# Second stage: the six MLP pieces of the next pair placed one by one between the key-value and numerator matmuls

## The diff under test

The first piece of the next pair goes ahead of the first key-value group, and the other five go one by one between the groups. The wait for VectorE's last read of the keys (`k_rd.wait(pe, it, 12)`) and the two waits for the next pair's tokens (`split`) move with the first piece. The last piece now stands ahead of the last numerator group, not behind it. The matmuls are the same in number and shape.

```diff
                     keys(it, 1)
 
+                    if more:
+                        k_rd.wait(pe, it, 12)
+                        for u in range(2):
+                            split(it + 1, 0, u)
+                        hidden(it + 1, 0, 0)
                     k_rd.wait(pe, it, 6)
-                    for j in range(2):
-                        key_values(it, 0, j)
+                    key_values(it, 0, 0)
+                    if more:
+                        hidden(it + 1, 0, 1)
+                    key_values(it, 0, 1)
                     k_rd.wait(pe, it, 12)
+                    key_values(it, 1, 0)
+                    if more:
+                        hidden(it + 1, 0, 2)
+                    key_values(it, 1, 1)
+                    if more:
+                        hidden(it + 1, 0, 3)
+                    kv_ok.wait(pe, it, 1)
                     q_ok.wait(pe, it, MT)
-                    for u in range(2):
-                        if more:
-                            split(it + 1, 0, u)
-                    for j in range(2):
-                        key_values(it, 1, j)
-                        if more:
-                            hidden(it + 1, 0, j)
-                    kv_ok.wait(pe, it, 1)
                     for j in range(2):
                         numerators(it, 0, j)
-                        if more:
-                            hidden(it + 1, 0, 2 + j)
+                    if more:
+                        hidden(it + 1, 0, 4)
                     kv_ok.wait(pe, it, 2)
-                    for j in range(2):
-                        numerators(it, 1, j)
-                        if more:
-                            hidden(it + 1, 0, 4 + j)
+                    numerators(it, 1, 0)
+                    if more:
+                        hidden(it + 1, 0, 5)
+                    numerators(it, 1, 1)
```

## What the kernel has to compute

```python
h = gelu(layernorm(x) @ mlp_w1.T + mlp_b1)        # 192 -> 768
x = x + (h @ mlp_w2.T + mlp_b2)                   # 768 -> 192
...
q_p = relu(ratio * q @ proj_mat.T) + EPS          # 12 heads, 64 features each
k_p = relu(ratio * k @ proj_mat.T) + EPS
kv = jnp.einsum('blhm,blhd->bhmd', k_p, v)
k_sum = k_p.sum(axis=1)
num = jnp.einsum('blhm,bhmd->blhd', q_p, kv)
den = jnp.einsum('blhm,bhm->blh', q_p, k_sum)
out = (num / den[..., None]).reshape(B, L, DIM) @ proj_w.T + proj_b
```

## Where the time went without the edit

| | |
|---|---|
| median of three runs | 1008.53 us (1001.79 to 1010.95) |
| the profiled execution | 1002.08 us, its span 1000.2 us |
| mean granted clock of TensorE in it | 0.809 |
| TensorE matmuls busy | 774.2 us (77%) |
| VectorE busy | 553.4 us (55%) |
| ScalarE busy | 395.8 us (40%) |
| GpSimd busy | 370.6 us (37%) |

### One profiled run, no edit

How to read it: one execution, slowest core, us unless ns; L and a number is a source line. 1 busy time by engine, 2 the same in 40 slices (tenths; PEclk the granted TensorE clock), 3 DMA queues, 4 the chain that set the end, 5 groups by cost and what they waited for, 6 DMA issues and landing times. The chain is left out here.

```text
span 1000.2 us, 16491 instructions
## 1 busy us (share of the span) xinstructions
PE 774.2 (77%) x5202; PEld 710.9 (71%) x5203; DVE 553.4 (55%) x1441; ACT 395.8 (40%) x1005; POOL 370.6 (37%) x472
## 2 busy tenths in 40 slices
PE   4667688988887455879769959979757769999990
PEld 2556678888777332869769949969646768898980
DVE  5456758777795443361753574275457563444444
ACT  5213667777777413411411320240135453444440
POOL 7204447565475621501200210120027776544220
PEclk9656978989989755885967678589558899999995
DMA  5693534662621060000100010000045651611116
GB/s 172 205 212 111 126 103 99 156 167 79 152 40 34 1 205 16 2 0 1 49 1 2 16 32 2 1 32 1 16 141 178 214 156 36 187 51 59 49 46 197
DMA packets 56588, 83.68 MB, mean 84 GB/s; under 512 B 11960, under 2 KB 44324, under 8 KB 56528
## 3 DMA queue, kind: packets, MB, share of 16 engines
q1 hardware_dynamic: 49408, 67.81, 24.7%
q0 software_dynamic: 6400, 14.22, 4.4%
q10 hardware_dynamic: 720, 0.89, 0.3%
HBM read 48.01 MB, written 34.71 MB: 83 GB/s over the span
## 5 line engine op out<-in xcount | busy, mean ns | idle before, releaser
L1547 POOL TENSOR_TENSOR b_GLO<-b_G,b_GHI 128x256 fp32r<-128x256 f32 x48 | 35.0, 734 | 196.8 <-ACT b_GHI L1621 196.7
L475 POOL TENSOR_TENSOR a_PL<-a_PF,a_PH 98x240 fp32r<-98x240 f32 x96 | 60.6, 652 | 84.0 <-ACT a_PH L609 58.8
L179 PE MATMUL PS<-c_WG,c_XH 128*128 (+1 forms) x224 | 82.5, 369 | 5.2 <-DVE c_XS L2279 3.9
L2291 DVE TENSOR_TENSOR c_H<-PS,c_SG 128x384 f32<-128x384 f32 x56 | 31.0, 555 | 78.6 <-PE PS L179 74.6
L2429 PE MATMUL PS<-c_WD,c_HH 128*128 (+1 forms) x336 | 65.2, 273 | 10.5 <-DVE c_HL L2284 10.5
L2187 POOL DMA_INDIRECT sc_routed_out<-c_Y,c_ids x40 | 39.1, 977 | 80.5 <-ACT c_Y L2240 76.4
L2429 PEld LDWEIGHTS PS<-c_WD,c_HH 128*128 128x128 f32 x336 | 55.6, 192 | 13.0 <-DVE c_HL L2284 12.2
L734 DVE TENSOR_TENSOR a_PL<-a_PF,a_PH 98x784 fp32r<-98x784 f32 x48 | 55.0, 1146 | 9.3 <-ACT a_PH L609 9.2
L1621 ACT ACTIVATE b_G<-PS,b_b 128x256 f32<-128x256 f32 x48 | 23.9, 499 | 91.4 <-PE PS L179 91.4
L179 PE MATMUL PS<-c_WG,c_XS 128*128 (+1 forms) x224 | 59.8, 349 | 0.0
L179 PEld LDWEIGHTS PS<-c_WG,c_XH 128*128 128x128 f32 x224 | 45.1, 201 | 11.4 <-issue 8.3
(11 more groups left out here) (358 smaller groups left out, 2607.6 us busy)
## 6 DMA issues: line engine op xcount, KB each, us to landing
c_rawg<-in_c_gu SPq DMA_DIRECT2D x18, 384.0 KB, 3.6
a_QA<-sc_rel SPq DMA_DIRECT2D x16, 336.0 KB
c_XT<-sc_sorted SPq DMA_DIRECT2D x56, 96.0 KB
a_QA<-sc_qk SPq DMA_DIRECT2D x16, 288.0 KB
a_KA<-sc_qk SPq DMA_DIRECT2D x16, 288.0 KB
sc_sorted<-z_zeros POOLq DMA_DIRECT2D x4, 960.0 KB, 9.6
sc_qk<-a_QKH SPq DMA_DIRECT2D x4, 768.0 KB, 3.4
sc_qk<-a_QKH SPq DMA_DIRECT2D x8, 384.0 KB, 5.5
```

What stands on the lines that cost most here:

```text
L179: ins = nc.tensor.matmul(out, a, b, start=(n == 0), stop=(n == len(terms) - 1 and not more))
L475: ins = pool.tensor_tensor(PL[0:rows, s % 2, cols], PF[0:rows, s % 2, cols], PH[0:rows, s % 2, cols].bitcast(F32), ALU.subtract)
L1547: pool.tensor_tensor(GLO[:, m, tokens(u)], G[:, k % 4, :], GHI[:, m, tokens(u)].bitcast(F32), ALU.subtract)\
L2291: dve.tensor_tensor(H[:, s, :], PS[:, tile_banks(s)[2], 0:FF], SG[:, s, :], ALU.mult).then_inc(h_ok.sem, 1)
```

## Expected

The prediction took TensorE's granted clock to set the pace where the change acts. Two added terms less one saving gave 1 to 2 us a pair, 3 to 6 us over three pairs, hence 1011 us, range 998 to 1019.

## Timing with the edit

The kernel now needs 1.4% less time.

The change made the kernel faster: 988.98 us in the median of four runs (983.22 to 994.64) against 1007.69 us before (four runs, 1001.79 to 1010.95), a ratio of 0.9861 with a 95% interval of 0.9817 to 0.9904. In a second session, with other runs of the kernel before beside it, the ratio was 0.9821 (0.9747 to 0.9895). The profiled execution took 992.76 us.

What follows compares the result with a forecast made beforehand.

Steps and rivals of the forecast that it cites:

- the mix is no denser than the one that stayed at half: Among the key-value groups, a piece per group or two leaves the clock's fall at about 454.5, perhaps a little later.
- The wait for the keys' last read: Before the first piece: TensorE begins at about 450.85, not 450.20; 0.65 us lost at full clock, 1.3 at half.
- The clock's later return: At the output's transposes, with no piece ahead, the clock may return one step later; projection slower by 1 to 2 us.
- The last piece's move: Between last numerators and projection the piece is gone: at most 1.2 us saved, about half given back by VectorE's division.
- The sum: Two terms added and one taken away: 1 to 2 us a pair, 3 to 6 us over three pairs with pieces.
- The strongest way to the other side: Early pieces hold full clock through all groups: 18.7 us become about 9.4 per pair, about 982 us; over 1% faster: 0.18.

## Looking back

### Why the prediction was wrong

- **The cause of the gain is TensorE's granted clock between the keys and the projection, and it was said to stay as it was.** The forecast was 1011 us, slower than before by 3 to 6 us; measured were 988.98. In the kernel before, 36 key-value matmuls of 34 columns stand in a row; the clock fell to half 4.0 to 4.8 us after the first of them in the three pairs that have pieces, and stayed there for 20.5, 27.3 and 20.5 us. With pieces of 256 columns among the key-value groups the clock stayed at full for longer: in the profiled run to 5.4 us after the first piece in the first pair, through the whole stretch in the second, to 9.5 us in the third. From the transposes among the keys to the projection the three pairs took 32.70, 32.93 and 32.32 us before, at a mean clock of 0.69, 0.66 and 0.68, and 31.88, 23.62 and 28.37 us after, at 0.70, 1.00 and 0.79. Length times clock is 21.7 to 23.6 us in all six.
- **The step that failed: "the mix is no denser than the one that stayed at half, so I expect the fall at about the same moment".** What was read was that one piece of 1.2 us to one group of 2.42 us does not bring a fallen clock back. From that it was concluded that the mix can't keep a clock that is still up. With one piece behind each key-value group and none ahead, two of three pairs ran all groups at full in 22.92 us, in the shortest of four runs. A mix that doesn't bring the clock back from half can still leave it at full.
- **Which part does it.** With the last piece alone moved ahead of the last numerators the kernel took 1.0004 of the time before (0.9971 to 1.0037), with the first piece alone ahead of the key-values, which leaves 48 narrow matmuls in a row, 1.0028 (0.9992 to 1.0065). With the pieces spread among the groups and only the last one put back behind the numerators it took 0.9894 (0.9834 to 0.9955), with them spread and none ahead of the key-values 0.9824 (0.9742 to 0.9905). In the traces of the three orders without pieces among the first 36 narrow matmuls the clock fell in nine pairs of nine, 2.7 to 4.9 us after the first of them; in the four traces with such pieces, four pairs of twelve had no fall before the projection, and six fell after 6.0 to 11.8 us. So the pieces among the key-value groups carry the gain, and the one ahead of them is not needed.
- **The wait for the keys' last read was right in kind and size.** The first piece was said to wait for it, at a price of 0.65 us a pair at the full clock. VectorE's read ended at 454.72, and TensorE sat idle for 0.45 us before the first piece at 454.77. At the full clock the stretch is 23.62 us with that wait ahead and 22.92 without it. It was a cost set against a gain that the sum didn't have.
- **The clock's later return came true in two pairs of three, and the second went the other way.** The forecast was that the clock comes back one step later, and the projection gets slower by 1 to 2 us a pair. In the first and the third pair the projection took 4.38 us at half, where it had taken 2.31 and 2.32 at full. In the second pair it had run at half before (4.37 us) and ran at full after (2.31): the first pair, from which this was read, doesn't stand for all three.
- **The last piece's move was right as a small term.** The forecast was at most 1.2 us, about half of it given back. From the last numerators to the projection it was 6.91 us before and 5.15 after in the first pair; 1.2 of that is the piece, now ahead of them, and some 0.55 us are gained.
- **The sum was added up a little short.** Its terms come to about 1 to 2.7 us a pair, not 1 to 2, and 3 to 6 us on top of 1008.53 are 1011.5 to 1014.5, not 1011. The miss doesn't hang on that.
- **The strongest way to the other side was the right mechanism, too large.** It took the clock as full in all three pairs, for 982 us. In two traces of the change one pair of three was full from end to end, one half-way, and one hardly better than before; the medians were 988.98 and 989.08 us. That mechanism should have carried the centre of the range, not its edge.

TensorE was busy all the time when the clock fell. Two stretches of the kernel before, first pair (the length, TensorE's busy time, the weight loads', and third from the end the granted clock):

```profile
453.00:454.00 1.00, 1.00 (x11) 1.00 (x10) 0.52 (x2) 0.00 (x0) 0.00 (x0) 1.00 0.00 0
```

```profile
454.52:473.21 18.69, 18.69 (x90) 18.69 (x90) 2.41 (x10) 3.14 (x8) 2.90 (x4) 0.50 0.00 0
```

Here the clock fell with no gap in the profile, behind matmuls of 34 columns. The Trainium skill, in "TensorE: Matmul & The Clock Gate", section "Why this matters for your kernels", advises against idle gaps between bursts of matmuls so that the clock isn't lost. In this kernel it was lost without one, and the measurement decides.

What stays open is which of the pairs keeps the clock in a run. The same program had the second pair at full in one run and the first in another. The same page of the Trainium skill, section "What's actually happening", says that the chip's look at TensorE's activity runs on freely and doesn't begin anew with the kernel. That agrees with pairs that differ from run to run, but no run here moved a stretch against it on purpose.

Two more things stay open. A row of 36 narrow matmuls alone does not settle it: with each piece computed twice in the order of before, the shortest of four runs kept the clock at full through the whole stretch in all three pairs. And in the two traces of the change all four falls came in a row of 24 narrow matmuls that its order leaves, or within 0.2 us behind one. No run broke these rows up; with the pieces spread but the last one put back, or with none ahead, the clock fell in a group of twelve too, so that may not be enough.

### What to carry to other kernels

Narrow matmuls in a long row can cost TensorE its clock although the engine never idles, and then what stands behind them runs at half, here for 20 us and more, although wide pieces stand among it. Where wide work is at hand, put a piece between the narrow groups from the first ones on, before the clock has fallen, and judge it by the stretch's length times its granted clock: if that product is unchanged, the gain is the clock's. Time several runs and look at each pair by itself, since the same order holds the clock in some of them only.

### What was not expected of the hardware

- The clock fell to 0.50 while TensorE was busy in every microsecond: in the kernel before at about 454.5, with 36 small matmuls just behind it.
- One program ran at different speeds: with each piece computed twice, four runs took 989.82 to 1027.88 us, the mean clock going from 0.829 to 0.786 in the same order. The shortest of them, with 90 more wide matmuls than the kernel before, was shorter than any run of that kernel timed beside it (997.52 to 1011.87). Only this one was traced, so what set the others back isn't shown.
- A gain of the clock in one stretch was followed by a loss in the next. After the change the third pair's stretch was 3.95 us shorter, and from its end to the last pair's projection the kernel took 70.84 us at a mean clock of 0.77, against 66.86 at 0.83 before. Some 2 us of it are the projection behind the stretch, which ran at half (4.38 us) and not at full (2.32). That the one loss comes from the other gain isn't shown.
